# Second stage of a vision block on one core: pairs of tiles, wide products in three fp32r passes

## The diff under test

Stage two is written out without a loop. Gate, up and expert products are made for a pair of tiles (256 tokens), half of the features at a time, so a step still makes 1024 results on each partition of each product. Operands are split into a rounded and a rest part, and each product is three fp32r passes. The weights' parts are made in the last steps of stage one. `hf`, `hfT`, `silu2` and `hid` are kept for pairs. The products are one step further ahead. The order of work of every engine is new. The top keys of tile 0 move into stage two; the norms of tiles 0 and 1 move from VectorE to ScalarE.

```diff
-        def by_feature(pe, ps, w, ms):
-            for m in ms:
-                for k in range(KD):
-                    i = pe.matmul(ps[:, m // 4, (m % 4) * 128:(m % 4 + 1) * 128],
-                                  w[:, k, m * 128:(m + 1) * 128], hfT[:, k, :], start=k == 0, stop=k == KD - 1)
+        def by_feature(pe, ps, w_hi, w_lo, c):
+            p, half = c // 2, c % 2
+            w = width(p)
+            for i in range(HM):
+                m = half * HM + i
+                cols = slice(m * 128, (m + 1) * 128)
+                dst = ps[:, i // 2, (i % 2) * PW:(i % 2) * PW + w]
                 for k in range(KD):
+                    pe.matmul(dst, w_lo[:, k, cols], hfT_hi[:, p % 2, k, 0:w], start=k == 0, stop=False)
+                    pe.matmul(dst, w_hi[:, k, cols], hfT_hi[:, p % 2, k, 0:w], start=False, stop=False)
+                    last = pe.matmul(dst, w_hi[:, k, cols], hfT_lo[:, p % 2, k, 0:w], start=False, stop=k == KD - 1)
...
+                def low_wide(n, lo, w, hi):
+                    dve.wait_ge(wide_hi, n + 1)
+                    dve.tensor_tensor(lo[:, :, :], w[:, :, :], hi[:, :, :], ALU.subtract).then_inc(wide_lo, 1)
...
+                    if has(1) and not has(2):
+                        low_simw()
+                        low_wide(1, wu_lo, wu, wu_hi)
                     if has(0) and not has(1):
-                        norm_of_phase_b(1)
+                        low_wide(2, wg_lo, wg, wg_hi)
...
+                def add_heads(t, half):
+                    n = 2 * half + 1
+                    dve.wait_ge(q["picked_ready"], PH * t + n + 1)
+                    if half:
+                        dve.wait_ge(q["rest_ready"], t + 1)
+                    dve.tensor_tensor(coef[:, half, :], coef[:, half, :],
+                                      pair[:, n, :, :].rearrange("p a b -> p (a b)"), ALU.add).then_inc(q["coef_ready"], 1)
...
             @block.vector
+                for t in range(-1, NB + 1):
+                    now, c = 0 <= t < NB, t + 2
+                    if now:
+                        top_keys(dve, t)
+                        top_pairs(dve, t)
+                    if t % 2 == 0 and t // 2 + 1 < NP:
+                        split_hfT(dve, t // 2 + 1)
+                    if t == -1:
+                        expert_silu(0)
+                    if now:
+                        pair_sums(t, 0)
+                        best_pairs(dve, t)
+                        relative(dve, t)
+                        pair_sums(t, 1)
+                    if c - 1 < 2 * NP:
+                        mlp_a(c - 1)
+                    if now:
+                        pair_sums(t, 2)
+                        normaliser(t)
+                    if t >= 1:
+                        weights(t - 1)
+                    if now:
+                        pair_sums(t, 3)
+                    if c - 1 < 2 * NP:
+                        mlp_b(c - 1)
+                    if now:
+                        pick(t, 0)
+                    if c < 2 * NP:
+                        expert_silu(c)
+                    if now:
+                        pick(t, 1)
+                    if t + 5 < NB:
+                        stats(dve, t + 5)
+                    if now:
+                        pick(t, 2)
+                        add_heads(t, 0)
+                    if t + 5 < NB:
+                        aggregate_f(dve, t + 5)
+                    if t >= 1:
+                        result(t - 1)
+                    if now:
+                        pick(t, 3)
+                        rest_of(t)
+                        add_heads(t, 1)
...
             @block.scalar
+                ups(0)
+                for t in range(-1, NB):
+                    now, c = t >= 0, t + 2
+                    if t % 2 == 0 and t // 2 + 1 < NP:
+                        round_hfT(act, t // 2 + 1)
+                    if c - 1 < 2 * NP:
+                        gates(c - 1)
...
+                    if now:
+                        exp_best(t)
+                        shares(t, 0)
+                        shares(t, 1)
+                    if c < 2 * NP:
+                        expert_tanh(act, c)
+                    if now:
+                        shares(t, 2)
+                    if c < 2 * NP:
+                        ups(c)
+                    if 1 <= t + 1 < NB:
+                        copy_sims(act, t + 1)
+                    if now:
+                        shares(t, 3)
+                    if 4 <= t + 4 < NB:
+                        norm_f(act, t + 4)
...
             @block.tensor
+                for t in range(-1, NB + 1):
+                    c = t + 2
+                    if t >= 1:
+                        mlp_out(t - 1)
+                    if c < 2 * NP:
+                        experts(pe, c)
+                    if t >= 1:
+                        transpose_coef(t - 1)
+                    if c < 2 * NP:
+                        ups_product(pe, c)
+                    if 1 <= t + 1 < NB:
+                        similarities(pe, t + 1)
+                    if t >= 1:
+                        experts_out(t - 1)
+                    if t % 2 and (t + 3) // 2 < NP:
+                        transpose_pair(pe, (t + 3) // 2)
+                    if c < 2 * NP:
+                        gates_product(pe, c)
```

More of the change, by code:

```diff
@@ L40 @@
 KF = F // 128
+NP = -(-NB // 2)
+HM = KF // 2
+PW = 2 * 128
 PH, NK, RET = 4, 64, 64
@@ L152, in vit_tower @@
         h1_stored = [sem("h1_stored0"), sem("h1_stored1")]
-        h_loaded = [sem("h_loaded0"), sem("h_loaded1")]
+        h_loaded = [sem("h_loaded0"), sem("h_loaded1"), sem("h_loaded2"), sem("h_loaded3")]
+        wide_hi = sem("wide_hi")
+        wide_lo = sem("wide_lo")
         simw_ps = sem("simw_ps")
         simw_ready = sem("simw_ready")
-        stf = sb("stf", [128, 2, 6])
-        mvf = sb("mvf", [128, 2, 2])
+        hx = sb("hx", [128, 4, D])
+        stf = sb("stf", [128, 4, 6])
+        mvf = sb("mvf", [128, 4, 2])
         vef = sb("vef", [128, 1])
[L161 to L165, removed]
+        neg_mean = sb("neg_mean", [128, 1])
+        rstdf = sb("rstdf", [128, 4])
+        shift = sb("shift", [128, 4])
+        hf = sb("hf", [128, 2, D])
+        hfT_hi = sb("hfT_hi", [128, 2, KD, PW], F32R)
+        hfT_lo = sb("hfT_lo", [128, 2, KD, PW], F32R)
         sims = sb("sims", [128, 2, 2, PH, NK])
-        gate = sb("gate", [128, 2, KF, 128])
-        gate_t = sb("gate_t", [128, 2, KF, 128])
-        de_t = sb("de_t", [128, NE // 128, 128])
+        de_t = sb("de_t", [128, HM, PW])
         top = sb("top", [128, 2, PH, T8])
@@ L174, in vit_tower, with sp_ @@
         neg_m = sb("neg_m", [128, PH])
+        with ExitStack() as cp:
+            def sp_(name, shape, dt=F32):
+                return cp.enter_context(nc.sbuf_tensor(name, shape, dt))
+            lin_w = sp_("lin_w", [128, KP, D])
+            lin_f = sp_("lin_f", [128, KP, D])
+            lin_c = sp_("lin_c", [128, KP, D])
+            mask_f = sp_("mask_f", [128, 2 * C + 2 * HB * C])
+            wqf = sp_("wqf", [RET, 2 * PH, D])
+            keys = sp_("keys", [RET, 2 * PH, NK])
+        down_hi = sb("down_hi", [128, KD, NE], F32R)
+        down_lo = sb("down_lo", [128, KD, NE], F32R)
+        wu_hi = sb("wu_hi", [128, KD, F], F32R)
+        wu_lo = sb("wu_lo", [128, KD, F], F32R)
+        wg_hi = sb("wg_hi", [128, KD, F], F32R)
+        wg_lo = sb("wg_lo", [128, KD, F], F32R)
         def ps(name, shape):
@@ new lines, in experts, with ups_product, gates_product @@
+        def experts(pe, c):
+            pe.wait_ge(q["hi_ready"], c // 2 + 1)
+            pe.wait_ge(q["lo_ready"], c // 2 + 1)
+            if c:
+                pe.wait_ge(q["silu_ready"], c)
+            by_feature(pe, ps_e, down_hi, down_lo, c).then_inc(q["e_ps"], 1)
+        def ups_product(pe, c):
+            if c:
+                pe.wait_ge(q["up_ready"], c)
+            by_feature(pe, ps_u, wu_hi, wu_lo, c).then_inc(q["up_ps"], 1)
+        def gates_product(pe, c):
+            if c:
+                pe.wait_ge(q["gate_ready"], c)
+            if c >= 3:
+                pe.wait_ge(q["wT_ready"], c - 2)
+            by_feature(pe, ps_g, wg_hi, wg_lo, c).then_inc(q["gate_ps"], 1)
@@ new lines, in transpose_pair, with similarities @@
+        def transpose_pair(pe, p):
+            tiles = range(2 * p, min(2 * p + 2, NB))
+            pe.wait_ge(q["hf_ready"], tiles[-1] + 1)
+            if p:
+                pe.wait_ge(q["sims_ready"], 2 * p - 1)
+            for k in range(KD):
+                for t in tiles:
+                    col = k * PW + t % 2 * 128
+                    i = pe.transpose(ps_m[:, col:col + 128], hf[:, t % 2, k * 128:(k + 1) * 128], ident[:, :])
+            i.then_inc(q["hfT_ps"], 1)
+        def similarities(pe, t):
+            p, cols = t // 2, slice(t % 2 * 128, t % 2 * 128 + 128)
+            pe.wait_ge(q["hi_ready"], p + 1)
+            pe.wait_ge(q["lo_ready"], p + 1)
+            if t:
```

(178 more changed lines are left out.)

465 lines of the change are left out of this document (132 added, 333 removed).

## The computation

```python
h = _L0_tok_ref(x, ...)                       # 64 images, 36 patches + 1 class token, width 256
h = h + _L0_attn_ref(_layernorm(h), ...)      # 16 heads
h = h + _L0_ffn_ref(_layernorm(h), ...)

def _L0_ffn_ref(hidden_states, ...):
    q = (hidden_states @ Wq).reshape(b, t, 2, H, RET // 2)
    sim = jnp.einsum('btphn,hkpn->pbthk', q, keys)          # H = 4 heads, 64 keys, two halves
    sc, ix = jax.lax.top_k(sim, KPH)                        # KPH = 8
    all_sc = (sx[..., :, None] + sy[..., None, :]).reshape(b, t, H, KPH * KPH)
    scores, pk = jax.lax.top_k(all_sc, KPH)
    idx = jnp.take_along_axis(all_ix, pk, axis=-1)
    de, ue = down_embed[idx], up_embed[idx]                 # 1024 experts
    w = jnp.einsum('btd,bthkd->bthk', hidden_states, de)
    w = jax.nn.silu(w) * jax.nn.softmax(scores, axis=-1)
    experts_states = jnp.einsum('bthk,bthkd->btd', w, ue)
    mlp = jax.nn.silu(hidden_states @ Wg + bg) * (hidden_states @ Wu + bu) @ Wd + bd
    return mlp + experts_states
```

## The kernel as it stood

| what | value |
|---|---|
| time, median of 3 runs | 702.48 us (700.53 to 704.99) |
| the profiled execution | 700.68 us, its span 698.9 us |
| busy over the span | PE 95%, DVE (VectorE) 88%, ACT (ScalarE) 63%, POOL (GpSimd) 36% |
| granted TensorE clock, mean | 0.983 |
| first operation of stage two on DVE | at 294.42 us |
| one 128x1024 ACT operation of the heads (L1310, L1314) | 1141 and 1151 ns |
| DVE `act_a` (L1205), `hid` (L1213), in stage two | 1547 and 1216 ns |

### Its profile

One profiled execution on the slowest core, in us unless ns is written; L12 is line 12 of the kernel. 1 busy time (PEld: TensorE's weight loads), 2 busy tenths in 40 slices (PEclk: granted clock), 3 DMA queues, 4 the chain that ended last, 5 costly groups with the idle time before them and its releaser, 6 DMA issues.

```text
span 698.9 us, 17463 instructions
## 1 busy us (share of the span) xinstructions
PE 666.7 (95%) x6552; PEld 599.6 (86%) x6552; DVE 612.9 (88%) x1217; ACT 441.0 (63%) x880; POOL 252.3 (36%) x391
## 2 busy tenths in 40 slices
PE   5699999999999998899999999999999999999986
PEld 4678888888888877799999999999999999999975
DVE  5478888888888876499999999999999999999995
ACT  2244453535454442498777797777797777797771
POOL 1166666665666656122212222212222212222000
PEclk9699999999999999999999999999999999999998
DMA  9491212122221100000000000000000000000000
GB/s 257 144 337 51 94 49 92 48 90 64 74 89 49 52 26 11 18 9 16 16 9 8 16 15 15 15 0 15 15 15 15 15 0 15 15 15 10 8 8 5
DMA packets 17747, 31.72 MB, mean 45 GB/s; under 512 B 2902, under 2 KB 11008, under 8 KB 17008
## 3 DMA queue, kind: packets, MB, share of 16 engines
q1 hardware_dynamic: 17008, 31.07, 14.0%
q10 hardware_dynamic: 704, 0.19, 0.2%
HBM read 26.38 MB, written 4.85 MB: 45 GB/s over the span
## 4 chain that ended last, share of the span: by engine, by line
PE 56%; DVE 1%; issue 0%; POOL 0%; DVEq 0%; POOLq 0%
PE ps_s L203 18%; PE ps_o L1380 10%; PE ps_o L1399 9%; PE ps_yl L203 9%; PE ps_s L1390 5%; PE ps_x L210 1%; PE ps_x L211 1%; PE ps_x L212 1%; PE ps_x L1354 1%; DVE pair L1157 0%; DVE wT L1196 0%; DVE pair L1165 0%; DVE hid L1213 0%; DVE act_a L1205 0%; DVE hfT_lo L1134 0%
## 5 line engine op out<-in xcount | busy, mean ns | idle before, releaser
L1098 POOL TENSOR_TENSOR hxb<-hx,bd 128x256 f32<-128x256 f32 x19 | 15.8, 832 | 244.4 <-DVE res L1221 244.4
L493 POOL TENSOR_TENSOR diag<-nident,mx 112x448 bf16<-112x448 f32 x88 | 85.6, 994 | 28.5 <-DVE mx L597 28.5
L1165 DVE SCALAR_TENSOR_TENSOR pair<-pair,best,epair 128x1024 f32<-128x1024 f32 x76 | 95.7, 1276 | 0.0
L1157 DVE TENSOR_TENSOR pair<-sims 128x1024 f32<-128x1024 f32 x76 | 91.6, 1226 | 4.1 <-POOL heads_one L1090 3.5
L1314 ACT ACTIVATE epair<-epair,rz 128x1024 f32<-128x1024 f32 x76 | 87.5, 1151 | 3.5 <-DVE rz L1151 1.1
L1310 ACT ACTIVATE epair<-pair,neg_m 128x1024 f32<-128x1024 f32 x76 | 86.7, 1141 | 0.0
L1380 PE MATMUL ps_o<-wd,hid 128*128 128x256 f32 x304 | 70.7, 387 | 5.5 <-DVE hid L1213 5.5
L777 ACT ACTIVATE kT<-ps_x,bk 128x112 f32<-128x112 f32 x44 | 13.2, 351 | 97.8 <-PE ps_x L920 97.8
L203 PEld LDWEIGHTS ps_yl<-hfT,down 128*128 128x128 f32 x608 | 72.2, 195 | 2.0 <-issue 0.3
L203 PE MATMUL ps_yl<-hfT,down 128*128 128x128 f32 x608 | 72.3, 278 | 0.0
L203 PE MATMUL ps_s<-hfT,wg 128*128 128x128 f32 x608 | 71.1, 275 | 0.0
(11 more groups left out here) (136 smaller groups left out, 1453.6 us busy)
## 6 DMA issues: line engine op xcount, KB each, us to landing
xT<-in_xT SPq DMA_DIRECT2D x22, 336.0 KB, 4.5
xin<-in_x SPq DMA_DIRECT2D x22, 336.0 KB, 4.6
hx<-h_dram SPq DMA_DIRECT2D x19, 128.0 KB, 2.0
h_dram<-h SPq DMA_DIRECT2D x21, 111.0 KB
out<-res SPq DMA_DIRECT2D x18, 128.0 KB, 1.9
down<-in_down SPq DMA_DIRECT2D x1, 1024.0 KB, 7.7
wg<-in_wg SPq DMA_DIRECT2D x1, 1024.0 KB, 9.7
wu<-in_wu SPq DMA_DIRECT2D x1, 1024.0 KB, 9.7
```

Of the source, the lines that this page charges most:

```text
L493: pool.tensor_tensor(diag[0:C, heads, :], nident[:, :].unsqueeze(1).to_broadcast([C, HB, C]), mx[:, heads].unsqueeze(2).to_broadcast([C, H ...
L1157: dve.tensor_tensor(pair[:, n, :, :], sims[:, u, 0, n, 0:XR].unsqueeze(2).to_broadcast([128, XR, NK]), sims[:, u, 1, n, :].unsqueeze(1).to ...
L1165: dve.scalar_tensor_tensor(pair[:, n, :, :].rearrange("p a b -> p (a b)"), pair[:, n, :, :].rearrange("p a b -> p (a b)"), best[:, n, T8 - ...
```

## Expected

Stage two was taken as bound by PE and DVE at once, so work taken from PE gains little. Sum: 702.5 - 4 (steps) + 5 (edges) = 703 us, range 693 to 712.

## Timing with the edit

New time over old: 1.0429, so slower.

The kernel became slower: 734.29 us (729.38 to 735.46) against 703.63 us, a ratio of 1.0429 with a 95% interval of 1.0368 to 1.0490. That is 30.7 us. The profiled execution spans 732.3 us.

A forecast was written before the change was run, and what follows sets the result against it.

The forecast's parts named there:

- both engines bound stage two: Middle of stage two: PE busy for 120.0 and DVE for 117.7 of 120 us, with the clock at full.
- work taken from TensorE gains little: Stage two's steps: three products save PE about 2.5 us a step, almost none of it on the path by itself.
- about 20.6: A step of stage two: the us that DVE alone needs, out of 21.03 us a step before the change.
- the late normaliser costs 0.5 us a step: Stage two: normaliser after the third pair sum, ScalarE scales about a microsecond later, last pick waits about 0.5 us each step.
- most of the gain: Stage two's steps: the part of the at most 9 us that the last pick's wait gives back, net about -4 us.
- a gain of at most 9 us: Stage two: DVE's idle time, about 0.4 us a step, and 0.1 us by splitting hfT once a pair: 0.5 x 18.
- only the pick would notice: Stage two: the last pick's wait, about 0.5 us a step, was the only wait counted for the later normaliser.
- -4 us for the steps: Steps of stage two: net of DVE's idle time won and the last pick's new wait.
- +5 for the edges: Start and end of stage two: about +9 us at the start, of which some 4 come back at the end.
- +9 us with 4 back at the end: DVE waits for gate, tanh and both MLP operations before the first top keys; some 4 us return in the half-empty last pair.
- The rival named: Stage two: ScalarE keeps up, steps take 20.2 us, kernel about 693 us; chance of faster by over 1% is 0.25.
- Its other condition: Stage two, in the 693 us case: the contention that makes act_a 0.3 us longer than hid goes too.

## Afterwards

### Why the prediction was wrong

The forecast was 703 us within 693 to 712, most likely no change. The kernel took 734.29 us, 4.3% more than before. The main cause is the place of one small pair of operations: VectorE's normaliser (`zsum`, `rz`, 0.18 us each), which all scalings of ScalarE wait for, stood behind `mlp_a` (the first MLP operation) and the third pair sum. With it moved back ahead of both, and nothing else changed, the kernel took 706.67 us (ratio to the kernel before 1.0019, 0.9985 to 1.0052): 27.6 of the 30.7 us.

**That both engines bound stage two, and that work taken from TensorE gains little: right in kind.** VectorE's busy time stayed (612.9 and 614.7 us). With the normaliser early, VectorE was busy for 118.3 of 120 us and odd and even steps took 20.15 and 20.75 us, 20.45 on average; "about 20.6" had been said. The fp32r passes came 0.12 us apart, as said, whenever the clock was full.

**That the late normaliser costs 0.5 us a step and gives back "most of the gain": the failed step.** The mechanism was the right one and was named, but the forecast counted one wait of one pick, the last of a step, which reads ScalarE's last scaled scores. It is a loop between two engines that ScalarE's position in the step closes. From the changed kernel's trace: top keys of an odd tile to the end of `rz`, 7.23 us (464.72 to 471.95); ScalarE's chain from there until the last pick can start, 10.79 us (to 482.74); the rest of the step on VectorE, 3.29 us (to 486.03). The sum is the step, 21.31 us, against 20.15 us of VectorE's own work. With the normaliser moved ahead of the third pair sum only, the first part was 6.1 us, the three parts came to about 19.9, less than VectorE's own work, the last pick waited for nothing, and odd steps took 20.15 us. The forecast's own terms were also at odds: a gain of at most 9 us less 0.5 us in each of 18 steps is 0 and not -4, which would have made it about 707 us.

**That only the pick would notice, and the path over TensorE costs nothing: missed altogether.** ScalarE's step ends with `hf`, which the transposes of the next pair on TensorE need in every second step. They waited 5.35 us; TensorE's clock, full before, was granted at 0.74 on average in the 6.3 us behind that idle time. It was at its lower level, 1.2 GHz, for about the first half of the next 24 passes, which were 0.21 us apart instead of 0.12 (after the first of these waits, 6.4 us at 347 us, all of them were). The product, the transposes of the coefficients and `wT`, which VectorE makes from them, came 2.4 us late. Even steps took 23.1 to 24.5 us, where VectorE's own work is 20.75. Either of two edits took most of the `wT` wait away: with the norm made at the start of ScalarE's step the kernel took 723.41 us, and with TensorE kept at work before the late norm, 724.31 us. The second shows what the clock is worth here: the same stretch took 1.44 us less. In both the last pick still waited 0.76 us in nearly every step, and most steps took 21.3 to 21.9 us, so the two gains, 10.9 and 10.0 us, are not shares of a sum. The Trainium skill, on the page "TensorE: Matmul & The Clock Gate", section "Part 1: The HAM clock gate", says that the low state is the default and that activity lifts it. The trace agrees: after 1.11 us of idle time the passes kept 0.12 us, after 5.35 us they did not, and they came back to 0.12 us while TensorE worked on the product. The length of the wait alone did not decide it, though: with the normaliser early, the same wait of 3.1 us was followed by a product at the low clock at 386 us and by one at the full clock at 513 us.

**Why the two belong together.** ScalarE takes its operations in the order of its program. The norm of the tile four ahead had its inputs an entire step before and yet ran last, behind the scalings that waited for `rz`. The Trainium skill, in the section "Architectural detail: the array is 16× 32×32, not 1× 128×128" of the page "TensorE: Matmul & The Clock Gate", calls ScalarE's and VectorE's queues strictly first in, first out, and the trace agrees: 2.51 us of waiting at one scaling moved all that followed. So one late `rz` reached VectorE by the picks and TensorE by `hf`. Moving the norm gained 10.9 us with the normaliser late and 4.3 us with it early (706.67 to 702.35 us, not clear of noise).

**The sum, by the profiled executions.** Forecast was -4 us for the steps and +5 for the edges.

| us | before | after | normaliser early | normaliser and norm early |
|---|---|---|---|---|
| top keys of tile 1 begin at | 311.96 | 329.02 | 327.70 | 327.61 |
| from there to those of tile 18 | 357.6 | 374.5 | 349.5 | 344.7 |
| from there to the end (the tail) | 29.4 | 28.8 | 28.2 | 28.3 |
| span | 698.9 | 732.3 | 705.4 | 700.6 |

The steps missed by 21 us: +16.9 instead of -4. The edges missed too: +16.5 instead of +5. Without the waits the steps do gain, 12.9 us, more than the forecast's "at most 9", and the edges spend it: with both edits (702.35 us, ratio 0.9996), the best of these kernels, the change is a draw.

**The start: forecast +9 us with 4 back at the end; the term of the edges was mis-sized.** With normaliser and norm early, tile 1 is 15.7 us later than before. Of this, 7.4 us lie between the last `h` of stage one and the first operation of stage two before, or the first top keys now, and 3.3 us in tile 0's step, whose top keys stood in stage one before: 10.7 us together, near the 9 that were forecast. The other 5.0 us were in no term: stage one ends later (295.45 us against 290.46), with the splitting of three weights among its work. The end of stage one lay anywhere from 293.4 to 298.8 us in traces whose stage one is the same, so a single trace doesn't price this to a microsecond. And the tail gave back 1.1 us and not 4. No run isolated the start.

**The rival named, 693 us because ScalarE keeps up,** needed steps of 20.2 us. The odd ones got there (20.15) once the early normaliser let ScalarE keep up; the even ones kept 0.6 us for the split of `hfT`, and the start was not paid for. Its other condition came true as well: VectorE's `mlp_a`, 1.55 us before, took 1.22 us.

### What to carry to other kernels

When the order of work changes, follow each small result that another engine waits for (here `rz`, 0.18 us) round the whole loop: producer, the consumer's entire queue behind it, and back. If that loop is longer than the busiest engine's own work, the loop is the step. Then ask what else stands behind the waiting operation in the same queue, and who needs it. In a trace, look for an engine that is *not* the bottleneck with one large releaser (ScalarE: 41 us for `rz`, from 1): harmless as idle time, and still the cause; with the normaliser early it was 3.9 us.

### What the runs showed of the hardware

- The idle time of TensorE cost twice, by itself and by the clock behind it. Adding 36 passes of work whose result is thrown away, in front of a wait, made the kernel 10.0 us faster (734.29 to 724.31 us): from the transposes to `wT`, 11.6 us instead of 13.0.
- The clock can eat a gain that is made upstream. With `hf` about 1.1 us earlier, but TensorE at a granted clock of 0.57 instead of 0.74 behind its wait, the stretch from the transposes to `wT` took 14.0 us instead of 13.0, and a pair of steps 44.4 us (548.17 to 592.57), as against 44.6 (486.03 to 530.62).
- The same wait did not always cost the clock. In one execution, with the same 16 passes in front of a wait of 3.1 us for `hf`, the 24 passes behind it were 0.21 us apart at 386 us (granted clock 0.53) and 0.12 us apart at 513 us (1.00). With the normaliser late and the norm early, a wait of 2.79 us at 517.6 us was enough for the first half of the passes to be 0.21 us apart.
